# Spread rows of two ticks in one transfer, weight pieces ahead of them, new orders and other filler matmuls

**Trace summary.** One profiled execution on the slowest core, in us unless ns is written; L12 is line 12 of the kernel. 1 busy time (PEld: TensorE's weight loads), 2 busy tenths in 40 slices (PEclk: granted clock), 3 DMA queues, 4 the chain that ended last, 5 costly groups with the idle time before them and its releaser, 6 DMA issues.

```text
span 254.3 us, 5063 instructions; the slowest of 8 cores (247.5 to 254.3 us)
## 1 busy us (share of the span) xinstructions
PE 233.3 (92%) x1373; PEld 188.7 (74%) x1373; DVE 178.0 (70%) x327; ACT 196.5 (77%) x512; POOL 136.4 (54%) x193
## 2 busy tenths in 40 slices
...
GB/s 103 287 3 50 54 122 159 142 66 106 201 129 86 116 78 58 30 78 65 49 62 25 74 70 42 3 0 0 4 0 1 3 1 3 0 3 0 22 23 43
DMA packets 13404, 15.01 MB, mean 59 GB/s; under 512 B 1664, under 2 KB 11840, under 8 KB 13376
## 3 DMA queue, kind: packets, MB, share of 16 engines
q1 hardware_dynamic: 12944, 14.29, 28.0%
...
## 4 chain that ended last, share of the span: by engine, by line
PE 49%; DMA 18%; ACT 9%; issue 8%; SPq 7%; DVE 5%; POOL 3%; ACTq 0%; DVEq 0%; POOLq 0%
PE bank L495 37%; DMA b_sb<-b_rows 12%; DMA b_rows<-bcf 4%; SPq L460 3%; SPq L471 3%; DVE state L1118 3%; PE bank L608 3%; PE bank L596 3%; ACT bank L836 2%; DMA h<-in_w_nat 2%; PE bank L528 2%; POOL state L972 2%; PE bank L641 2%; ACT xn L714 1%; DVE prod L1143 1%
## 5 line engine op out<-in xcount | busy, mean ns | idle before, releaser
L972 POOL TENSOR_TENSOR state<-du,b_sb 128x512 f32<-128x512 f32 x61 | 77.2, 1278 | 24.6 <-DMA b_sb<-b_rows 9.8
L1118 DVE TENSOR_TENSOR_SCAN state<-bank,carry,state 128x512 f32<-128x512 f32 x48 | 60.7, 1275 | 6.6 <-ACT bank L836 3.4
L836 ACT ACTIVATE bank<-delta,neg_a 128x255 f32<-128x255 f32 (+1 forms) x128 | 56.5, 471 | 2.2 <-DVE state L1118 1.9
L1143 DVE TENSOR_TENSOR prod<-state,bank 128x512 f32<-128x512 f32 x64 | 43.2, 675 | 20.8 <-PE bank L596 9.6
L982 POOL TENSOR_TENSOR root<-ssq,minus_half 128x2 f32<-128x2 f32 (+1 forms) x25 | 15.9, 636 | 52.9 <-ACT xn L714 52.8
L710 ACT ACT_TABLE_LOAD x25 | 32.1, 1283 | 2.6 <-issue 2.2
L608 PE MATMUL bank<-ident,prod 128*128 128x128 f32 x224 | 32.5, 275 | 1.2 <-POOL prod L979 1.2
L495 PE MATMUL bank<-g,H 128*128 128x256 f32 (+1 forms) x160 | 30.9, 340 | 0.2
L495 PE MATMUL bank<-h,H 128*128 128x256 f32 (+1 forms) x160 | 30.8, 340 | 0.1
L608 PEld LDWEIGHTS bank<-ident,prod 128*128 128x128 f32 x224 | 26.8, 142 | 4.9 <-POOL prod L979 2.0
L596 PE MATMUL bank<-bc,sel_c 128*128 128x256 bf16 x124 | 24.9, 281 | 4.4 <-DVE prod L1143 4.0
...
## 6 DMA issues: line engine op xcount, KB each, us to landing
...
H<-in_h SPq DMA_DIRECT2D x8, 256.0 KB, 9.9
...
W<-in_w SPq DMA_DIRECT2D x2, 256.0 KB, 15.6
...
```

The source lines that it names most:

```text
L836: nc.scalar.activation(da_of(k, d), delta[:, d, t0:t0 + T], ACT.Exp, scale=neg_a[:, d * NS + n:d * NS + n + 1]).then_inc(mine(step), 1)
L972: last = nc.gpsimd.tensor_tensor(state[:, k % RING, :, 0:T], du[:, :, t0:t0 + T], b_sb[:, k % SLOTS, None, 0:T].to_broadcast([P, ND, T]), ...
L1118: last = nc.vector.tensor_tensor_scan(tile, bank[k % 2][:], tile, carry[:, n, 0:1] if c else 0.0, ALU.mult, ALU.add)
L1143: last = nc.vector.tensor_tensor(prod[:, k % PRODS, :, 0:T], state[:, k % RING, :, 0:T], c_of(k)[:, None, :].to_broadcast([P, ND, T]), ALU ...
```

**Old kernel.**

- time, median of 3 runs (lowest to highest): 256.23 us (254.17 to 258.85)
- the profiled execution: 256.0 us; span of its slowest core 254.3 us, of the fastest 247.5 us
- busy, of the span: TensorE 92%, ScalarE 77%, VectorE 70%, GpSimd 54%
- chain of waits, by engine: TensorE 49%, DMA 18%, ScalarE 9%, issue 8%, SyncE's queue 7%, VectorE 5%, GpSimd 3%
- mean granted TensorE clock, slowest core: 0.966
- broadcasts `b_sb<-b_rows`: 61 of 128 KB, 5.7 us to landing (median)
- pieces `H<-in_h`: 8 of 256 KB, 9.9 us to landing
- selector matmuls `c` (L596): 124, 60 of them repeats
- repeated zeros matmuls `hot` (L528): 60, of 512 columns

**Computes.**

```
proj = u @ W_x.T
d_in, Bm, Cm = split(proj, [D_INNER, D_INNER + D_STATE])    # D_INNER 256, D_STATE 16
delta = softplus(d_in @ W_dt.T + b_dt);  A = -exp(A_log)
dA  = exp(delta[..., None] * A)
dBu = delta[..., None] * Bm[:, :, None, :] * u[..., None]
state = state * dA_t + dBu_t;  y_t = einsum('bdn,bn->bd', state, c_t)   # for each t
y = (y + u * D) * silu(z);  out = layernorm(y @ W_out.T + residual)
# then, each with a layer norm, a modulation and a gated residual:
h = silu(x @ w1.T * s) * (x @ w2.T * s); h = gelu(h @ h1.T * s); h = gelu(h @ h2.T * s); h @ w3.T * s
# a second recurrence over time, and a mixture of 8 experts with the 2 highest gates
```

**Change tried.** Broadcasts: one DMA brings the rows of two ticks (256 KB), into a ring of 5 slots of two rows, and DRAM holds the rows of a chunk one behind the other. Two ticks instead of three take their row from a matmul. Queue: the first four weight pieces stand ahead of the first `bout`; the others are spread, one after each pair of rows, to tick 26. Fillers: of the 60 `hot` matmuls 32 stood amid the ticks 16 to 27 and 6 at the end, and 60 repeats of `c` in ticks 16 to 47; now all 60 `hot` stand ahead of tick 2, with 256 columns instead of 512, and `c` is issued once a tick. The orders of TensorE, ScalarE, VectorE and GpSimd are new throughout; the instructions in them are the same, but for one `dbu` that moves from VectorE to GpSimd.

```diff
-SLOTS = 8
-NEAR = 3
+SLOTS = 5
+NEAR = 2
 ORDERS "P" (TensorE)
-hot.0*8 icen.0@5 wcf.0@6 wcf.1@7 modp@6 ...
-icen.2@7 hot.1*10 icen.1@6 bsp.2@5 c.0 bsp.0@7 hot.2*4 bsp.1@5 itr.2@7 ...
-c.16*5 hot.3*6@5 c.17*4 turn.0@6 y0.1 c.18*3 dt.3.0@5 cen.0.0@6 c.19*2 ys.17 ys.18 c.20*6 hot.4*7@7 tr.0.0@6
-c.21*3 ys.19 hot.5*2@7 c.22*6 hot.6*5@7 ys.21 c.23*7 cen.0.1@6 c.24*6 ys.22 ys.23 c.25*8 hot.7*3@7 tr.0.1@6
-hot.8*3@7 gate.0.2@6 c.26*6 hot.9*6@7 c.27*6 gate.0.3@5 ys.25 c.28*6 c.29*3 ...
+hot.0*17 icen.0@5 hot.1*2 modp@6 wcf.1@7 wcf.0@6 itr.0@5 dtf.0@7 conv.0.0@5 conv.0.1@7 dtf.1@6 bc.0@7 dt.0.0@6
+dt.0.1@5 hot.2*9 c.0 icen.1@7 hot.3*8 bsp.1@6 bsp.0@5 hot.4*14 icen.2@5 icen.3@6 itr.1@7 hot.5*10 conv.1.0@7
+c.1 conv.1.1@5 c.2 y0.0 ys.0 ys.1 c.3 ...
+outf@7 c.17 y0.1 dt.3.1@5 turn.0@7 bc.3@6 c.18 cen.0.0@7 c.19 ys.17 ys.18 c.20 ys.19 dt.3.0@5 c.21 tr.0.0@7
+c.22 cen.0.1@7 ys.21 c.23 ys.22 c.24 c.25 ys.23 c.26 tr.0.1@7 c.27 ys.25 ys.26 gate.0.3@7 c.28 gate.0.1@6 c.29
 ORDERS "D" (SyncE's queue)
-bout.0 b.3 b.4 b.5 b.6 b.7 b.8 b.9 b.10 getw12.0 b.11 getw12.1 b.12 geth1.0 b.13 geth1.1 b.14 geth1.2 b.15
-geth1.3 bout.1 b.16 geth2.0 b.17 geth2.1 b.18 geth2.2 b.19 geth2.3 b.20 getw3.0 b.21 getw3.1 b.22 getw3.2 b.23
-getw3.3 b.24 b.25 b.26 bout.2 b.27 b.28 b.29 ...
+getw12.0 getw12.1 geth1.0 geth1.1 bout.0 b.2 b.4 b.6 geth1.2 b.8 geth1.3 b.10 geth2.0 bout.1 b.12 geth2.1 b.14
+geth2.2 b.16 geth2.3 b.18 getw3.0 b.20 getw3.1 b.22 getw3.2 b.24 getw3.3 b.26 b.28 b.30 bout.2 b.32 b.34 ...
-        cold = sb("cold", [P, 512], BF16)
+        cold = sb("cold", [P, 256], BF16)
-        b_sb = sb("b_sb", [P, SLOTS, TMAX])
+        b_sb = sb("b_sb", [P, SLOTS, 2 * TMAX])
-        b_rows = nc.dram_tensor("b_rows", (NS, L), F32, kind="Internal").ap()
+        b_rows = nc.dram_tensor("b_rows", (1, NS * L), F32, kind="Internal").ap()
                     elif kind == "bout":
-                        sp.dma_start(cut(b_rows, c), cut(bcf[0:NS, :], c)).then_inc(b_rows_out[c], 16)
+                        t0, T = CHUNKS[c]
+                        rows = b_rows[0, NS * t0:NS * (t0 + T)].rearrange("(n t) -> n t", n=NS)
+                        sp.dma_start(rows, cut(bcf[0:NS, :], c)).then_inc(b_rows_out[c], 16)
                     elif kind == "b":
-                        if k - SLOTS >= NEAR:
-                            sp.wait_ge(*done("dbu", k - SLOTS))
-                        sp.dma_start(b_sb[:, k % SLOTS, 0:T], b_rows[n:n + 1, t0:t0 + T].to_broadcast([P, T])).then_inc(
-                            b_full[k % SLOTS], 16)
+                        for old in (k - 2 * SLOTS, k - 2 * SLOTS + 1):
+                            if old >= NEAR:
+                                sp.wait_ge(*done("dbu", old))
+                        at = NS * t0 + n * T
+                        slot = k // 2 % SLOTS
+                        sp.dma_start(b_sb[:, slot, 0:2 * T], b_rows[0:1, at:at + 2 * T].to_broadcast([P, 2 * T])).then_inc(
+                            b_full[slot], 16)
                     elif kind == "hot":
-                            last = nc.tensor.matmul(o, cold[:, 0:P], cold[:], start=True, stop=True)
+                            last = nc.tensor.matmul(o[:, 0:256], cold[:, 0:P], cold[:], start=True, stop=True)
                     elif kind == "dbu":
-                        pool.wait_ge(b_full[k % SLOTS], 16 * (k // SLOTS + 1 - sum(q % SLOTS == k % SLOTS for q in range(NEAR))))
+                        pair, slot = k // 2, k // 2 % SLOTS
+                        pool.wait_ge(b_full[slot], 16 * sum(q % SLOTS == slot for q in range(NEAR // 2, pair + 1)))
-                                                       b_sb[:, k % SLOTS, None, 0:T].to_broadcast([P, ND, T]), ALU.mult)
+                                                       b_sb[:, slot, None, k % 2 * T:(k % 2 + 1) * T].to_broadcast([P, ND, T]), ALU.mult)
```

More of the change, by code:

```diff
@@ L82 @@
-c.11 conv.3.1@6 ys.9 c.12 z.0.0@7 ys.10 c.13 z.1.0@6 ys.11 c.14 ys.12 ys.13 c.15 ys.14 bc.3@6 ys.15 dt.3.1@7
-c.16*5 hot.3*6@5 c.17*4 turn.0@6 y0.1 c.18*3 dt.3.0@5 cen.0.0@6 c.19*2 ys.17 ys.18 c.20*6 hot.4*7@7 tr.0.0@6
-c.21*3 ys.19 hot.5*2@7 c.22*6 hot.6*5@7 ys.21 c.23*7 cen.0.1@6 c.24*6 ys.22 ys.23 c.25*8 hot.7*3@7 tr.0.1@6
-hot.8*3@7 gate.0.2@6 c.26*6 hot.9*6@7 c.27*6 gate.0.3@5 ys.25 c.28*6 c.29*3 ys.26 ys.27 gate.0.0@7 c.30 y0.2
-ys.29 c.31 ys.30 gate.0.1@7 up.0.0@5 up.0.2@6 ys.31 up.0.1@7 c.32 turn.1@6 up.0.3@7 c.33 cen.1.0@6 h1.0.2@7
@@ L87 @@
[L87 to L101, removed]
@@ L102 @@
-e1.2.1@3 cb.0@1 sw.2@3 ao.3@4 hot.10*2@0 cen.3.4@4 ao.4@7 hot.11*2@0 cen.4.4@7 tr.3.4@4 hot.12*2@0 lg.3@4
-tr.4.4@7 e1.3.1@3 e1.3.0@1 lg.4@7 cb.2@4 sw.3@7 e1.4.0@1 e1.4.1@3 sw.4@2 cb.3@7 cb.4@2
+hot.0*17 icen.0@5 hot.1*2 modp@6 wcf.1@7 wcf.0@6 itr.0@5 dtf.0@7 conv.0.0@5 conv.0.1@7 dtf.1@6 bc.0@7 dt.0.0@6
+dt.0.1@5 hot.2*9 c.0 icen.1@7 hot.3*8 bsp.1@6 bsp.0@5 hot.4*14 icen.2@5 icen.3@6 itr.1@7 hot.5*10 conv.1.0@7
+c.1 conv.1.1@5 c.2 y0.0 ys.0 ys.1 c.3 dt.1.1@5 c.4 ys.2 bc.1@7 dt.1.0@6 c.5 mod2@7 itr.2@6 ys.3 ys.4 ys.5
@@ new lines @@
+itr.3@5 conv.2.0@6 c.6 conv.2.1@7 c.7 conv.3.0@5 c.8 z.3.0@6 ys.6 c.9 ys.7 dt.2.0@6 c.10 dt.2.1@5 ys.8 c.11
+ys.9 z.0.0@7 c.12 ys.10 bc.2@6 c.13 ys.11 ys.12 conv.3.1@5 c.14 z.2.0@6 c.15 ys.13 ys.14 z.1.0@5 c.16 ys.15
+outf@7 c.17 y0.1 dt.3.1@5 turn.0@7 bc.3@6 c.18 cen.0.0@7 c.19 ys.17 ys.18 c.20 ys.19 dt.3.0@5 c.21 tr.0.0@7
+c.22 cen.0.1@7 ys.21 c.23 ys.22 c.24 c.25 ys.23 c.26 tr.0.1@7 c.27 ys.25 ys.26 gate.0.3@7 c.28 gate.0.1@6 c.29
+y0.2 gate.0.0@5 ys.27 c.30 gate.0.2@6 up.0.1@7 up.0.2@5 up.0.3@6 c.31 ys.29 up.0.0@7 ys.30 c.32 ys.31 turn.1@7
@@ new lines @@
+c.33 cen.1.0@7 h1.0.2@6 c.34 h1.0.3@5 ys.33 c.35 h1.0.0@7 c.36 h1.0.1@6 tr.1.0@7 ys.34 c.37 ys.35 cen.1.1@7
+c.38 h2.0.1@6 c.39 ys.37 ys.38 c.40 tr.1.1@7 c.41 ys.39 h2.0.3@5 c.42 h2.0.0@7 y0.3 c.43 ys.41 ys.42 c.44
+gate.1.2@7 gate.1.0@5 c.45 gate.1.1@6 ys.43 gate.1.3@5 c.46 up.1.0@7 up.1.1@6 c.47 up.1.2@5 up.1.3@7 ys.45
+h2.0.2@6 ys.46 h1.1.0@7 c.48 ys.47 down.0@6 c.49 turn.2@3 ys.48 cen.0.2@6 h1.1.2@7 c.50 cen.2.0@3 c.51
+tr.0.2@6 h1.1.1@5 cen.0.3@6 ys.49 c.52 h1.1.3@3 ys.50 c.53 tr.0.3@6 ys.51 ys.52 c.54 gts.0@6 c.55 ys.53 ys.54
@@ new lines @@
+tr.2.0@3 h2.1.0@5 ys.55 cen.2.1@3 c.56 h2.1.3@6 c.57 ys.56 h2.1.2@7 c.58 h2.1.1@3 c.59 tr.2.1@7 ys.57 ys.58
+down.1@3 gate.2.3@7 gate.2.2@5 up.2.2@6 gate.2.0@7 gate.2.1@3 up.2.0@5 up.2.3@7 up.2.1@6 c.60 ys.59 cen.1.2@3
+ao.0@6 h1.2.0@5 h1.2.2@7 c.61 h1.2.1@3 c.62 h1.2.3@6 tr.1.2@0 cen.0.4@1 ys.60 ys.61 cen.1.3@7 ys.62 c.63
+h2.2.2@6 ys.63 tr.1.3@7 h2.2.3@2 turn.4@4 turn.3@0 tr.0.4@1 gts.1@7 cen.3.0@0 lg.0@4 cen.4.0@1 h2.2.1@7
+tr.3.0@0 h2.2.0@6 tr.4.0@1 cen.3.1@0 e1.0.1@7 cen.4.1@1 ao.1@5 tr.3.1@0 down.2@2 gate.3.2@1 tr.4.1@4
@@ new lines @@
+gate.3.1@0 up.3.3@5 gate.3.3@7 cen.2.2@2 up.3.2@6 gate.3.0@3 gate.4.3@4 gate.4.1@7 e1.0.0@0 gate.4.2@1
+up.3.0@7 up.3.1@3 gate.4.0@4 up.4.1@5 cen.1.4@2 tr.2.2@1 up.4.2@7 up.4.3@5 up.4.0@3 h1.3.2@6 cen.2.3@4
+h1.4.0@3 h1.3.3@5 h1.3.0@7 h1.3.1@1 h1.4.1@2 tr.2.3@1 tr.1.4@5 h1.4.2@7 gts.2@1 h2.3.0@7 h2.3.2@0 h2.3.3@4
+h2.3.1@6 h1.4.3@4 down.3@6 h2.4.1@4 h2.4.2@6 cen.3.2@3 h2.4.3@7 sw.0@0 h2.4.0@2 tr.3.2@3 ao.2@6 cen.3.3@3
+down.4@2 cen.2.4@6 lg.1@5 cen.4.2@2 tr.3.3@3 cb.0@0 gts.3@3 tr.4.2@2 tr.2.4@6 e1.1.0@5 cen.4.3@2 lg.2@6 sw.1@3
@@ L104 @@
+e1.1.1@0 tr.4.3@2 gts.4@2 ao.3@6 e1.2.1@5 cen.3.4@6 e1.2.0@0 cb.1@3 ao.4@6 tr.3.4@5 sw.2@0 cen.4.4@6 e1.3.1@5
+lg.3@2 tr.4.4@6 e1.3.0@2 lg.4@6 e1.4.0@0 e1.4.1@3 sw.3@4 cb.2@7 sw.4@3 cb.3@4 cb.4@3
 """,
     "A": """
-cond isq.0 wconv.1 imod.0 u.0.0 u.0.1 bcf.0 bch.0 nega bcm.0 sexp.0 isq.2 sln.0 inrm.2 skip.0.0 isq.1 da.0.0
-da.0.1 da.1.0 inrm.1 imod.2 da.1.1 isq.3 da.2.0 da.2.1 imod.1 da.3.0 da.3.1 skip.0.1 inrm.3 da.4.0 da.4.1
-u.1.1 u.1.0 da.5.0 da.5.1 imod.3 da.6.0 da.6.1 ra.1.1 da.7.0 bcf.1 da.7.1 ra.1.0 da.8.0 da.8.1 bch.1 da.9.0
@@ L109 @@
[L109 to L128, removed]
@@ L129 @@
-g2.3.2 g2.3.0 g2.4.0 tt.1 g2.4.3 g2.4.2 g2.4.1 sq.3.2 sq.2.4 m2.3 sq.4.2 eg.1.1 sq.3.3 nrm.2.4 eg.1.0 m2.4
-m4.2 sq.4.3 xp.3 th.3 xp.4 tt.2 th.4 eg.2.1 sq.3.4 eg.2.0 sq.4.4 m4.3 m4.4 eg.3.1 eg.3.0 tt.3 tt.4 eg.4.0
-eg.4.1
+cond isq.0 wconv.1 imod.0 u.0.0 u.0.1 nega bcf.0 bch.0 bcm.0 sexp.0 sln.0 isq.1 skip.0.0 da.0.0 da.1.0 da.0.1
+da.1.1 inrm.1 skip.0.1 isq.2 imod.1 da.2.0 da.2.1 da.3.0 inrm.2 da.3.1 isq.3 da.4.0 da.4.1 u.1.0 u.1.1 da.5.0
+da.5.1 inrm.3 da.6.0 da.6.1 bcf.1 da.7.0 da.7.1 ra.1.0 da.8.0 ra.1.1 da.8.1 sexp.1 imod.2 sln.1 da.9.0 da.9.1
@@ new lines @@
+bch.1 imod.3 da.10.0 skip.1.1 da.10.1 da.11.0 da.11.1 u.2.0 u.2.1 u.3.0 bcm.1 skip.1.0 zs.3.0 da.12.0 da.12.1
+da.13.0 ra.2.1 da.13.1 fd.1 ra.2.0 da.14.0 da.14.1 sexp.2 da.15.0 fx.17 da.15.1 sln.2 fx.16 bcf.2 da.16.0
+da.16.1 da.17.0 da.17.1 u.3.1 zs.2.0 fx.18 zs.0.0 zs.1.0 da.18.0 da.18.1 da.19.0 da.19.1 bch.2 fx.19 ygc.0
+fx.20 da.20.0 bcm.2 da.20.1 da.21.0 da.21.1 sq.0.0 fx.21 da.22.0 ra.3.1 da.22.1 fx.22 fd.2 nrm.0.0 fx.23
+da.23.0 da.23.1 da.24.0 fx.25 fx.24 ra.3.0 da.24.1 skip.2.0 sq.0.1 da.25.0 da.25.1 fx.26 da.26.0 da.26.1
@@ new lines @@
```

(26 more changed lines are left out.)

48 lines of the change are left out of this document (30 added, 18 removed).

**After the run.** The kernel now needs 4.7% less time.

| | before | after |
|---|---|---|
| time, median (lowest to highest) | 255.81 us (253.0 to 274.88, 10 runs) | 244.19 us (242.12 to 257.75, 10 runs) |
| ratio of the times | 1 | 0.9534, 95% interval 0.9483 to 0.9586 |
| the profiled execution; span of its slowest and its fastest core | 256.0; 254.3 and 247.5 us | 241.45; 239.7 and 237.5 us |

The change makes the kernel 4.7% faster.

What follows compares the result with a forecast made beforehand. The prediction took waits for broadcast rows in ticks 8 to 27 to bound the kernel where the change acts. From 256.2 us it took 8 for the rows and added 2 for clock and early pieces: 250 us, between 242 and 260.

Steps and rivals of the forecast that it cites:

- the scan waits for rows around ticks 8 to 27: Ticks 8 to 27: the chain stands on broadcast rows for 7.25 and 12.96 us, and GpSimd idles 9.8 us for them.
- The reason given: Queue for two ticks: 768 KB at 172 GB/s takes 4.5 us, more than VectorE needs; the new 512 KB takes 3.0 us.
- The four early weight pieces: Weight queue: four pieces go out early, when the DMA engines are less used, but stand ahead of the first rows.
- The term of about 8 us for the rows: Ticks 8 to 27: most of GpSimd's 9.8 us idle behind rows goes, a gain of about 8 us.
- The term of 2 us against: TensorE idling more at 65 to 100 us, perhaps at half clock, and early pieces ahead of first rows: 2 us lost.
- the end can move only because fillers leave room: TensorE behind the scan: full, 20.00 of 20 us; removing 32 zeros matmuls, some 14 us, and selector repeats leaves room.
- The way to the other side: Clock falls for most of 65 to 110 us, first broadcast held behind 1 MB of weights: about 262 us; slower, chance 0.17.

Runs made afterwards that it cites:

- the transfers alone: Kernel before with row pairs, ring of 5 pairs, new DRAM layout and the new order of SyncE's queue; other orders and fillers kept: 245.02 us, ratio 0.9601.

**Why the prediction was right in its direction, wrong in its reason and short in its size.**

The main cause of the gain is where the rows of B lie in DRAM. With nothing else changed, rows 1 KB apart instead of 4 KB took the kernel to 245.15 us from between 253.8 and 256.75 us, ratio 0.9605, while the whole change gives 0.9534 (255.81 to 244.19 us). Pairs whose rows stayed 4 KB apart took 255.93 us, ratio 1.0026; single rows 5 KB apart had core spans of 242.5 us (median) against 251.8. The prediction did not speak of the layout. It forecast a gain of 6 us and the gain is about 12. That the change went the forecast way is luck in this respect: it happened to move the rows as well.

- That the scan waits for rows around ticks 8 to 27, and that this is what the change relieves: right. GpSimd's idle time ahead of `dbu` fell from 24.6 to 9.9 us, the part put down to rows from 9.8 to 0.8. With the layout alone the chain of waits, which had 18% DMA and 7% queue, has no row left, and 0% queue.
- The reason given, that a weight piece with each row makes 768 KB for two ticks, which at 172 GB/s take 4.5 us, too long for the scan, while 512 KB do not: this is the step that failed. With the layout alone all 768 KB stay, and the wait is gone. With the full change, its 512 KB for two ticks included, but rows 4 KB apart again, GpSimd waits 10.8 us for rows. Nor was 172 GB/s a limit: the kernel before has a slice of 201 GB/s amid the ticks, and with the layout alone there are slices of 242 and 235. The row transfers themselves ran slowly, at 50 GB/s where the new layout moves 166. The chain of the kernel before had a sign of it that was left out: it stands on rows for 10.29 us from 18.96 us on, longer than the 7.25 us that were quoted, with one weight piece on the queue behind the first eight rows (the second went out at 27.8 us). Rows issued up to 36 us took 11.1 us to land (median), and 4.2 with the new layout.
- The four early weight pieces, held to help: with the new layout they bring nothing, 245.0 us with them and 245.3 without.
- The term of about 8 us for the rows: too small, it is about 10 us (ratio 0.9605). It was taken from the 9.8 us of GpSimd's idle time that the profile puts down to rows. Another 4.2 us ahead of `dbu`, in four pieces between 60 and 84 us, had no releaser that the profile shows; they too are gone with the new layout, and the idle time falls by 13.1 us in all (24.6 to 11.5). The scan keeps 10.8 us of it on the slowest core. On the median core the layout alone gives 7.9 us (249.4 to 241.5), as forecast, and on the slowest 10.8 (254.3 to 243.5): the slow rows cost some cores more than others, and the slowest sets the time.
- The term of 2 us against, for the clock and for pieces ahead of the first rows: as a cost it was near. Taking out the 38 zeros matmuls and the 60 repeats alone costs 0.6% (1.006, 1.0015 to 1.0104), and the pieces cost nothing. But the place was wrong. The clock at 0.50 from 80 to 100 us left the scan where it was (scan 63 at 181.0 against 180.5 us, median of the cores); most of the cost came behind the last scan, where the clock fell again and the stretch grew from 68.8 to 70.5 us.
- A gain from the new orders: the sum had no term for it, and gave no reason. The orders, the fillers and one matmul row less together gain some 2 us net: with the transfers alone the eight cores take 241.4 to 243.2 us, with the full change 237.5 to 239.7. The two ratios, 0.9601 and 0.9534, have overlapping intervals, so this is not a firm size. It comes early: scan 16 starts 4.4 us sooner than with the transfers alone (60.6 to 56.2, median of the cores), and 1.5 us are given back behind scan 63. Which of the orders does it was not tried. With the old transfers the new orders gained nothing (254.39 and 257.07 us).
- That the end can move only because fillers leave room: wrong in its second half. The end moved by as much as the scan (68.8 us from scan 63 to the end before, with the transfers alone and with the layout alone) with every filler still in place. They were not in the way.
- The way to the other side, a clock that falls for long: it fell, to 0.68 and 0.64 between 70 and 90 us, and the scan did not suffer, with VectorE busy 19.6 of 20 us.

Put together, the sum should have read about 10 us for the rows and about 2 us more for the rest, not 8 less 2.

The Trainium skill, page "DMA: Bandwidth & Descriptors", section "Latency and other measured facts", says that copies between DRAM tensors slow down when the rows of the partitions are a large power of two apart, 164 GB/s at 2 MiB against 207 GB/s at 512 KiB and 214 GB/s for 4 MiB padded by 4 KiB, and advises to pad the distance by a few KiB or to lay the tiles out contiguously. Both kinds of cure work here: 5 KB apart and back to back. Going by its figures, where 512 KiB is already near the full rate, one would take 4 KB for harmless; for rows of 1 KB that are each read by 128 partitions the runs show otherwise, and the measurement decides.
